# LayerNorm 2 on VectorE from PSUM, output projection in fp32, variance columns on ScalarE, one block scale

## The edit

- `y_norm` is dropped on ScalarE and GpSimd. VectorE does it in two stages: `y_gain` computes (y - mean) * gated gamma out of PSUM into the new buffer `y_u`, which has room for four tiles; `y_add` multiplies by the reciprocal root and adds the residual. `project_qk` of the next row now waits for `y_gain` (`u_ready`).
- For LayerNorm 2 the columns of the negated mean and of mean times root are dropped. For all three LayerNorms the variance-plus-epsilon column, and for LayerNorm 1 and 3 the negated mean, are now made by ScalarE instead of VectorE.
- The output projection takes oT and Wo in fp32, one product per 128 rows, instead of three passes of split parts; the splits of both operands are dropped (`attend` on ScalarE, `attend_low`, `set_wo`).
- Quantisation uses one scale per block for both the division and the multiplication, instead of two.
- The lists in `ORDER` are laid out anew for GpSimd, ScalarE, VectorE and TensorE (not shown).

```diff
@@ -197,13 +194,13 @@
         head_mask = sb("head_mask", [P, P])
         half_neg = sb("half_neg", [P, T])
         neg_one = sb("neg_one", [P, 1])
-        ds_scale = sb("ds_scale", [P, 2])
+        eps_ln = sb("eps_ln", [P, 2])
         rows = sb("rows", [P, R_END], F32R)
         caT = sb("caT", [P, KC, NB])
         bvT = sb("bvT", [P, KC, NB])
         wqk = [sb(f"wqk_{n}", [P, KC, 2 * D], F32R) for n in ("hi", "lo")]
...
@@ -274,7 +268,7 @@
 
 
         xq_m = sb("xq_m", [P, 2, XB])
-        xq_ds = sb("xq_ds", [P, 2, 2, XB])
+        xq_ds = sb("xq_ds", [P, 2, XB])
         xq_r = sb("xq_r", [P, 2, XB])
...
@@ -589,7 +577,11 @@
 
             def y_stats(b, pair):
 
-                normaliser(b, 2, ve2, nm2, rstd2, nmr2, 2, pair)
+                cols = slice(2 * pair, 2 * pair + 2)
+                reached(pool, "ve2_ready", b, 2, pair)
+                reached(pool, "x1_ready", b, T, 2 * pair + 1, T)
+                pool.tensor_tensor(rstd2[:, cols], ve2[:, cols], half_neg[:, cols],
+                                   ALU.pow).then_inc(S["rstd2_ready"], 1)
 
             def x1_stats(b, pair):
...
@@ -609,21 +601,6 @@
                 reached(pool, "qks_ready", b, T, t, 2)
                 pool.tensor_tensor(qk_prod[:, t % 2], f_qk[:, t, 0:D], f_qk[:, t, D:],
                                    ALU.mult).then_inc(S["prod_ready"], 1)
-
-            def y_norm(b, pair):
-
-                reached(pool, "g_bc_ready", b, 1, 0)
-                tiles = (2 * pair, 2 * pair + 1)
-                for t in tiles:
-                    reached(pool, "norm2_ready", b, T, t)
-                    reached(pool, "x1_ready", b, T, t, 2)
-                    pool.tensor_tensor(y_g[:, t % 2], y_n[:, t % 2], g_bc[:, 0:D], ALU.mult).then_inc(S["y_g_ready"], 1)
-                reached(pool, "norm3_ready", b, T, tiles[1], T)
-                reached(pool, "kept", b, 1, 0, 1)
-                for t in tiles:
-                    reached(pool, "y_g_ready", b, T, t)
-                    reached(pool, "xb_ready", b, T, t)
-                    pool.tensor_tensor(x1[:, t], y_g[:, t % 2], xb[:, t], ALU.add).then_inc(S["x1_ready"], 1)
 
             def modulate(b, t):
 
...
@@ -680,12 +657,37 @@
                 pool.tensor_tensor(y_out[:, t], f_o[:, t % 2], x1r[t], ALU.add).then_inc(S["out_ready"], 1)
 
             run("gpsimd", dict(
-                set_rows=set_rows, set_wo=set_wo, w_fit=w_fit, w_fill=w_fill, stats=stats, y_stats=y_stats,
-                x1_stats=x1_stats, shift=shift, project_qk=project_qk, y_norm=y_norm, modulate=modulate, x_fit=x_fit,
+                set_rows=set_rows, w_fit=w_fit, w_fill=w_fill, stats=stats, y_stats=y_stats,
+                x1_stats=x1_stats, shift=shift, project_qk=project_qk, modulate=modulate, x_fit=x_fit,
                 x_fill=x_fill, h_fit=h_fit, h_fill=h_fill, residual=residual))
 
         @block.scalar
         def _(act):
+            def moments(b, n, mv, ve, nm, eps, groups, k):
+
+                cols = slice(k * T // groups, (k + 1) * T // groups)
+                if b == 0 and n == 1:
+                    act.wait_ge(U["consts_ready"], 1)
+                reached(act, f"mv{n}_ready", b, T, cols.stop - 1)
+                reached(act, f"nmr{n}_ready", b, groups, k, groups)
+                act.activation(ve[:, cols], mv[:, cols, 1], ACT.Identity,
+                               bias=eps).then_inc(S[f"ve{n}_ready"], 1)
+                act.activation(nm[:, cols], mv[:, cols, 0], ACT.Copy, scale=-1.0).then_inc(S[f"nm{n}_ready"], 1)
+
+            def stats_join(b, _):
+                moments(b, 1, mv1, ve1, nm1, eps_ln[:, 0:1], 1, 0)
+
+            def y_join(b, pair):
+
+                cols = slice(2 * pair, 2 * pair + 2)
+                reached(act, "mv2_ready", b, T, 2 * pair + 1)
+                reached(act, "rstd2_ready", b, 2, pair, 2)
+                act.activation(ve2[:, cols], mv2[:, cols, 1], ACT.Identity,
+                               bias=eps_ln[:, 1:2]).then_inc(S["ve2_ready"], 1)
+
+            def x1_join(b, pair):
+                moments(b, 3, mv3, ve3, nm3, eps_ln[:, 0:1], 2, pair)
+
             def set_c(*_):
 
...
@@ -792,20 +789,6 @@
                 reached(act, "o_mm", b, KC, KC - 1, KC)
                 act.activation(wvs[0][:], qk_bank[1][:].rearrange("p (k e) -> p k e", k=KC),
                                ACT.Copy).then_inc(S["wvs_hi_ready"], 1)
-
-            def attend(b, n):
-
-                reached(act, "o_ready", b, KC, n)
-                reached(act, "y_mm", b, T, T - 1, T)
-                act.activation(oT[0][:, n], oT_f[:, n], ACT.Copy).then_inc(S["o_hi_ready"], 1)
-
-            def y_norm(b, pair):
-
-                reached(act, "nmr2_ready", b, 2, pair)
-                for t in (2 * pair, 2 * pair + 1):
-                    reached(act, "y_g_ready", b, T, t, 2)
-                    act.activation(y_n[:, t % 2], qk_bank[pair][:, t % 2 * D:(t % 2 + 1) * D], ACT.Identity,
-                                   bias=nmr2[:, t:t + 1], scale=rstd2[:, t:t + 1]).then_inc(S["norm2_ready"], 1)
 
             def modulate(b, t):
 
...
@@ -901,19 +885,10 @@
 
                 tiles = tiles_of(groups, k)
                 reached(dve, f"bn{n}_ready", b, T, tiles[-1])
-                reached(dve, f"nm{n}_ready", b, groups, k, groups)
+                reached(dve, "ve2_ready" if n == 2 else f"nm{n}_ready", b, groups, k, groups)
                 dve.memset(wait_pad[:, 2 * n - 2 + k:2 * n - 1 + k], 0.0)
                 for t in tiles:
                     dve.bn_aggr(mv[:, t], stat[:, t]).then_inc(S[f"mv{n}_ready"], 1)
-
-            def moments(b, n, mv, ve, nm, eps, groups, k):
...
@@ -924,9 +899,6 @@
 
             def stats_means(b, _):
                 means(b, 1, stat1, mv1, 1, 0)
-
-            def stats_join(b, _):
-                moments(b, 1, mv1, ve1, nm1, EPS_BLOCK_LN, 1, 0)
 
             def set_c(*_):
 
...
@@ -1113,15 +1085,9 @@
                 reached(dve, "o_mm", b, KC, n)
                 reached(dve, "rT_ready", b, KC, n)
                 reached(dve, "bvs_ready", b, 1, 0)
-                reached(dve, "o_lo_ready", b, KC, n, KC)
+                reached(dve, "y_mm", b, T, T - 1, T)
                 dve.scalar_tensor_tensor(oT_f[:, n], tr_bank[n][:], bvs[:, n:n + 1], rT[:, n], ALU.add,
                                          ALU.mult).then_inc(S["o_ready"], 1)
-
-            def attend_low(b, n):
-
-                reached(dve, "o_hi_ready", b, KC, n)
-                dve.tensor_tensor(oT[1][:, n], oT_f[:, n], oT[0][:, n].bitcast(F32),
-                                  ALU.subtract).then_inc(S["o_lo_ready"], 1)
 
             def y_stats(b, pair):
 
@@ -1135,8 +1101,26 @@
             def y_means(b, pair):
                 means(b, 2, stat2, mv2, 2, pair)
 
-            def y_join(b, pair):
-                moments(b, 2, mv2, ve2, nm2, EPS_ATTN_LN, 2, pair)
+            def y_gain(b, pair):
+
+                reached(dve, "g_bc_ready", b, 1, 0)
+                for t in (2 * pair, 2 * pair + 1):
+                    reached(dve, "mv2_ready", b, T, t)
+                    reached(dve, "x1_ready", b, T, t, T)
+                    dve.scalar_tensor_tensor(y_u[:, t], qk_bank[pair][:, t % 2 * D:(t % 2 + 1) * D], mv2[:, t, 0:1],
+                                             g_bc[:, 0:D], ALU.subtract, ALU.mult).then_inc(S["u_ready"], 1)
+
+            def y_add(b, pair):
+
+                tiles = (2 * pair, 2 * pair + 1)
+                reached(dve, "rstd2_ready", b, 2, pair)
+                reached(dve, "norm3_ready", b, T, tiles[1], T)
+                reached(dve, "kept", b, 1, 0, 1)
+                for t in tiles:
+                    reached(dve, "u_ready", b, T, t)
+                    reached(dve, "xb_ready", b, T, t)
+                    dve.scalar_tensor_tensor(x1[:, t], y_u[:, t], rstd2[:, t:t + 1], xb[:, t], ALU.mult,
+                                             ALU.add).then_inc(S["x1_ready"], 1)
 
             def x1_stats(b, pair):
 
...
@@ -1165,17 +1146,15 @@
                 reached(dve, "xq_m_ready", b, T, t)
                 reached(dve, "xq_r_ready", b, T, t, 2)
                 reached(dve, "xq_ready", b, T, t, 2)
-                dve.scalar_tensor_tensor(xq_ds[:, :, s].rearrange("p n t b -> p n (t b)"),
-                                         xq_m[:, s].rearrange("p t b -> p (t b)").unsqueeze(1).broadcast_to([P, 2, n * XB]),
-                                         MIN_MAX, ds_scale[:].unsqueeze(2).broadcast_to([P, 2, n * XB]), ALU.max,
-                                         ALU.mult).then_inc(S["xq_ds_ready"], n)
+                dve.tensor_scalar(xq_ds[:, s], xq_m[:, s], MIN_MAX, SCALE_DOWN[0], ALU.max,
+                                  ALU.mult).then_inc(S["xq_ds_ready"], n)
 
             def x_invert(b, t):
 
                 s = x_slots(b, t)
                 reached(dve, "xq_ds_ready", b, T, t)
                 reached(dve, "xq_v_ready", b, T, t, 2)
```

(86 more changed lines are left out.)

213 lines of the change are left out of this document (72 added, 141 removed).

## What the kernel has to compute

```python
def _L0_attn_ref(...):                       # x is the modulated LayerNorm 1
    q = (x @ Wq + bq) @ Wq2 + bq2; k = ...; v = ...      # 16 heads of 16
    q = jax.nn.elu(q) + 1.0; k = jax.nn.elu(k) + 1.0
    S = jnp.einsum('bhld,bhle->bhde', k, q)
    out = jnp.einsum('bhmd,bhde->bhme', v, S)
    qks = jnp.einsum('bhld,bhld->bhl', q, k) + EPS_QK
    out = (out / qks[..., None]) @ Wo + bo
    y = x + out
    mu, var = mean(y), var(y)
    return gamma * (y - mu) * jax.lax.rsqrt(var + EPS_LN) + beta    # LayerNorm 2

def fp4_quant_dequant(x):                    # blocks of 16
    scale = max(max(abs(xb)) / 6.0, 1e-12)
    return _GRID[searchsorted(_MID, abs(xb / scale))] * sign(xb) * scale

x: (32, 512, 256), hidden width 704, c: (32, 256)
sa, ca, ga, sb, cb, gb = silu(c) @ wmod
h = layernorm(x) * (1 + ca) + sa
x = x + ga * attn(h)                         # becomes x1
h = layernorm(x) * (1 + cb) + sb             # LayerNorm 3 in the kernel's names
hidden = silu(fp4(h) @ fp4(w_gate).T) * (fp4(h) @ fp4(w_up).T)
x = x + gb * (fp4(hidden) @ fp4(w_down).T)
```

## Where the time went without the edit

| | |
|---|---|
| time, median of 3 executions | 270.8 us (269.67 to 271.88) |
| profiled execution, its own time | 270.94 us |
| its span on the slowest core | 269.0 us |
| spans of the 8 cores | 265.4 to 269.0 us |
| PE busy (TensorE matmul) | 240.4 us, 89% |
| DVE busy (VectorE) | 219.4 us, 82% |
| POOL busy (GpSimd) | 199.2 us, 74% |
| ACT busy (ScalarE) | 138.5 us, 51% |
| DVE: low part of oT (L1123) | 8 x 868 ns |
| DVE: variance and mean columns (L915, L916), two tiles at a time | 16 x 169 ns, 16 x 350 ns |
| DVE: both block scales of the hidden values (L1229) | 15 x 395 ns |
| ACT: high part of oT (L800), normalised y (L807) | 8 x 625 ns, 16 x 564 ns |

### One profiled run, no edit

The page is one execution under the profiler, slowest core; times in us unless marked ns, Lnnn a source line. Parts: engine busy times, 40 slices in busy tenths (PEclk is TensorE's granted clock), DMA queues, the critical chain, the costliest instruction groups (busy, mean ns, idle before and its releaser), DMA issues.

```text
span 269.0 us, 4777 instructions; the slowest of 8 cores (265.4 to 269.0 us)
## 1 busy us (share of the span) xinstructions
PE 240.4 (89%) x1482; PEld 211.1 (78%) x1482; DVE 219.4 (82%) x498; ACT 138.5 (51%) x242; POOL 199.2 (74%) x237
## 2 busy tenths in 40 slices
PE   8689988697978998999999999998899779889984
PEld 7664677496667986898999889988899769779863
DVE  2467998965898999989999997998868797897862
ACT  2116466444676777655637865751544344345420
POOL 7324596575997788997699999696698979655561
PEclk9779999959999999999999999999999997999999
DMA  5995000200002000000200002000000002001102
GB/s 131 307 316 198 0 1 0 78 2 2 0 2 79 0 0 2 0 2 2 79 2 0 2 1 78 2 0 1 1 4 0 0 2 78 0 4 39 39 2 78
DMA packets 3488, 10.36 MB, mean 38 GB/s; under 512 B 644, under 2 KB 900, under 8 KB 3208
## 3 DMA queue, kind: packets, MB, share of 16 engines
q1 hardware_dynamic: 3464, 10.06, 11.5%
HBM read 7.96 MB, written 2.10 MB: 37 GB/s over the span
## 4 chain that ended last, share of the span: by engine, by line
PE 29%; issue 12%; POOL 7%; DVE 2%; ACT 1%; POOLq 0%; DVEq 0%; ACTq 0%
PE bank L1285 12%; PE bank L1573 7%; PE bank L1495 2%; PE bank L1425 2%; PE bank L1554 2%; POOL hq_v L661 2%; POOL y_out L680 2%; PE bank L1489 1%; POOL hq L670 1%; POOL h2m L633 1%; PE bank L1517 1%; POOL xq_v L644 1%; PE bank L1525 1%; DVE hq_t L1245 1%; DVE xq_t L1186 0%
## 5 line engine op out<-in xcount | busy, mean ns | idle before, releaser
L1285 PE MATMUL bank<-wgu_hi,tailT_hi 128*128 128x352 f32 x128 | 43.1, 337 | 1.7 <-ACT sg L872 1.3
L1285 PE MATMUL bank<-wgu_lo,tailT_hi 128*128 128x352 f32 x128 | 41.4, 324 | 0.0
L1285 PE MATMUL bank<-wgu_hi,tailT_lo 128*128 128x352 f32 x128 | 41.3, 323 | 0.0
L670 POOL TENSOR_TENSOR hq<-hq_t,hq_ds 128x704 f32<-128x704 f32 (+1 forms) x17 | 23.8, 1400 | 14.3 <-DVE hq_t L1252 14.2
L1285 PEld LDWEIGHTS bank<-wgu_hi,tailT_hi 128*128 128x128 f32 x128 | 24.0, 188 | 4.7 <-issue 2.6
L661 POOL TENSOR_TENSOR hq_v<-hh,hq_r 128x704 f32<-128x704 f32 (+1 forms) x17 | 22.8, 1346 | 6.3 <-DVE hq_r L1238 6.1
L530 POOL TENSOR_TENSOR rstd<-ve,half_neg 128x2 f32<-128x2 f32 (+1 forms) x20 | 18.2, 910 | 10.6 <-DVE ve L915 10.6
L872 ACT ACTIVATE sg<-bank 128x352 f32<-128x352 f32 x32 | 14.8, 461 | 19.2 <-PE bank L1285 19.0
L1285 PEld LDWEIGHTS bank<-wgu_lo,tailT_hi 128*128 128x128 f32 x128 | 24.1, 188 | 0.1
L1285 PEld LDWEIGHTS bank<-wgu_hi,tailT_lo 128*128 128x128 f32 x128 | 24.0, 188 | 0.0
L863 ACT ACTIVATE tailT_hi<-bank 128x512 fp32r<-128x512 f32 (+1 forms) x18 | 9.9, 549 | 24.1 <-PE bank L1525 20.0
(11 more groups left out here) (208 smaller groups left out, 815.0 us busy)
## 6 DMA issues: line engine op xcount, KB each, us to landing
x_in<-in_x SPq DMA_DIRECT2D x4, 512.0 KB, 3.3
out<-y_out SPq DMA_DIRECT2D x7, 256.0 KB, 2.1
gu_x<-in_gate_up_raw SPq DMA_DIRECT2D x2, 512.0 KB, 8.4
qk_w<-in_qk_pack SPq DMA_DIRECT2D x1, 1024.0 KB, 10.3
m_rest<-in_mod_rest SPq DMA_DIRECT2D x1, 1024.0 KB, 14.1
v_w<-in_v_pack SPq DMA_DIRECT2D x1, 768.0 KB, 16.1
dn_x<-in_down_raw SPq DMA_DIRECT2D x1, 704.0 KB, 17.5
m_first<-in_mod_first SPq DMA_DIRECT2D x1, 512.0 KB, 7.3
```

What stands on the lines that cost most here:

```text
L670: pool.tensor_tensor(blocks(hq[:, t % 2, c]), blocks(hq_g[:, c]), spread(hq_ds[:, t % 2, 1, g]), ALU.mult).then_inc(S["hq_ready"], 1)
L1285: last = pe.matmul(out_, a, w, start=n == 0, stop=n == len(pairs) - 1)
```

## A guess before measuring

TensorE was taken to set the pace from 75 us almost to the end. From 270.8 us, 7.5 us of closed gaps came off and 2.2 us of fp32 cost were added: 265.5 us, range 261 to 271.

## Timing with the edit

New time over old: 0.9615, so faster.

The changed kernel takes 259.99 us as a median (259.22 to 261.35), the kernel before 270.48 us in the same comparison. The ratio is 0.9615 with a 95% interval of 0.9572 to 0.9657: 10.5 us faster, twice the 5.3 us that were forecast. The profiled execution has a span of 259.5 us on the slowest core, and the eight spans lie between 253.4 and 259.5 us. The ratios in this document leave out the executions in which the cores of one die, or of both, ran at a lower granted clock and took some per cent longer, and where a kernel had no others, only its cores with the usual clock are compared.

What follows compares the result with a forecast made beforehand.

Steps and rivals of the forecast that it cites:

- GpSimd loses 24 us, VectorE ends about level, ScalarE below: LayerNorm 2: GpSimd loses 11.9 + 12.1 us, VectorE takes 32 instructions but ends about level, ScalarE ends below its present load.
- The path from the statistics to x1 gets shorter: LayerNorm 2: only one VectorE pass is left behind the power, so x1 comes sooner; no separate size given.
- The fp32 projection costs TensorE 0.14 us a tile, 2.2 us: Output projection: two fp32 matmuls, 0.90 us, replace six split ones, 0.76 us; +0.14 us in 16 tiles, 2.2 us.
- Only the gaps that were read, the start and the drain can give time back: Whole kernel: TensorE sets the pace from 75 us almost to the end, so only its gaps yield gain, 7.5 us.
- 1.5 us from 60 to 75 us: Stretch from 60 to 75 us: 1.5 us of TensorE's 3.2 us idle time would be gained.
- 2 us from 75 to 126 us: Stretch from 75 to 126 us: 2 us would be gained.
- 4 us around the last batch row: Around the last batch, 200 to 225 us (3.6 us idle) and the drain: 4 us would be gained.
- none in the middle: Middle of the kernel: no gain, as TensorE idles only 0.2 us of the 24 from 126 to 150 us.
- The gap of 3.6 us at 200 to 225 us would partly close: Stretch from 200 to 225 us: TensorE's 3.6 us idle of 25 is counted, with the drain, towards 4 us of gain.
- The way to the other side: VectorE, 22.1 us of 24 busy, becomes late: nothing gained, 0.1 us lost per tile, 274.6 us; slower by over 1% 0.12.
- the three stretches that were read: TensorE's idle time read in three windows: 60 to 75 us 3.2 us, 126 to 150 us 0.2 us, 200 to 225 us 3.6 us.

Runs made afterwards that it cites:

- the control kernel: The changed kernel with the three-pass output projection and its splits put back and the lists behind the set-up fitted again; ratio 1.0413 against the kernel before.

## Looking back

### Why the prediction was wrong

The direction was right and the size half of what was measured: 5.3 us were forecast, 10.5 us came.

The main cause of the 10.5 us is that TensorE's idle time between 45 and 200 us of the span fell from 11.2 to 3.5 us a core, and that took the moved work and the new order lists together. GpSimd lost 24 us of products and sums to 15.5 us of VectorE passes, VectorE was paid back with the split and the columns, and the order lists were laid out for just this load. Two runs show that the changed kernel lives on both halves. With 32 idle products put back on GpSimd alone it took 14.0 us more and its idle time in that stretch went back to 11.4 us. With the old lists under the changed code it took 22.6 us more (idle time 15.1 us). The relief is not enough alone: LayerNorm 2 moved to VectorE under the old lists made the kernel before 8.7 us slower. Only the fp32 projection was seen to carry a gain of its own: alone in the kernel before it brought 2.6 us. How the other 8 us are to be divided between the moved work and the lists stays open, but for one gap: 2.3 us of idle time from 45 to 60 us went with TensorE's new list, which puts two transpositions of the weights between the attention and the projection. The gap is there in all four kernels with the old order, at 2.8 to 2.9 us, and at 0.5 to 1.1 us where the new order stands. The variance columns on ScalarE and the single block scale were not tried alone. Whether lists laid out as well for the old work would have come as far was tried with lists fitted by small moves, and the control kernel came out 13 us slower by the fit itself, so it is not answered.

Point by point:

- *GpSimd loses 24 us, VectorE ends about level, ScalarE below.* Right: GpSimd 199.2 to 169.0 us, VectorE 219.4 to 217.3, ScalarE 138.5 to 131.1.
- *The path from the statistics to x1 gets shorter.* Right: for the first pair of tiles on core 4 it takes 4.9 us from the start of the power to x1 written before, and 2.5 us after.
- *The fp32 projection costs TensorE 0.14 us a tile, 2.2 us.* Right in size: 0.15 us a tile, 2.4 us. But it was booked as a pure cost; as a part it is a gain of 2.6 us. TensorE had not waited for the split itself (0.1 us of idle time before the projection). But VectorE's low part of oT, 1.73 us long at 185 us, stood before an operation that TensorE waited for, and without the split the idle time from 175 to 200 us falls from 2.0 to 0.3 us.
- *Only the gaps that were read, the start and the drain can give time back: 1.5 us from 60 to 75 us, 2 us from 75 to 126 us, 4 us around the last batch row, none in the middle.* This is the step that failed. The two stretches that it sized came out near it: 1.1 us of idle time went from 60 to 75 us and 2.3 us from 75 to 126 us. But two gaps had no term: 45 to 60 us, where 2.8 us became 0.5, and 175 to 200 us, where 2.0 us became 0.3, 4.0 us together. And after 200 us, where 4 us of gain were put, the idle time fell by 0.9 us. The middle had been called free of gaps from one window (126 to 150 us), and the gap at 175 us lies behind it.
- *The same by milestones.* Take the transpositions of the hidden tiles, 16 in a kernel, as the median of the cores. The first came 4.9 us earlier (98.7 to 93.8 us), and up to the fourth another 0.3 us was gained. From the fourth to the ninth 62.6 us became 57.2 us, and from the ninth to the last 63.2 us became 62.3 us. The new list of TensorE does a tile of the output projection (1.3 us) before the fourth instead of behind it, and half a tile of the down projection (1.4 us) behind the ninth instead of before it; a small stage of 0.4 us went the other way. With that taken out the gain is about 6 us up to the fourth milestone (134 us before), 3 us from there to the ninth, where the forecast had only the fp32 cost, and 2 us from there to the end, where it had put 4 us.
- *The gap of 3.6 us at 200 to 225 us would partly close.* It did not: 4.2 us idle on the slowest core after the change, and 3.7 us before and after in the mean of the cores. There TensorE waits for the quantised tiles (1.1 us for xq and 0.8 us for hq on the slowest core), whose path (GpSimd, ScalarE, VectorE, GpSimd) the change leaves nearly as it is.
- *The way to the other side: VectorE becomes the late engine, 274.6 us.* This is what the moved work does without its lists: 279.2 us by the ratio for LayerNorm 2 alone, 282.7 us by that for all parts. The lists decided that it did not happen here. The forecast gave the new lists no term at all, in neither direction.

### What to carry to other kernels

When five engines run fixed lists, moving work changes which entry each engine stands before, and a list laid out for another load can cost more than the move brings: here the same moved code was 22.6 us apart under two sets of lists. So the worth of a part can't be read from undoing it in place; striking entries out is fair, adding them is not. And read TensorE's idle time over the whole span, per stretch and with its releasers, before calling the rest free of gaps: the three stretches that were read left out 45 to 60 and 175 to 200 us, where 4.0 us of idle time went.

### What the runs showed of the hardware

VectorE's pass with its tensors in SBUF stretches while GpSimd computes, the one that reads PSUM doesn't. Both passes of LayerNorm 2 in the run with idle products on GpSimd (ns: least, median, most, all from the view of the tile on core 3):

```profile
L1121 DVE SCALAR_TENSOR_TENSOR y_u<-bank,mv,g_bc x16: 452/476/485, 63.5 to 220.1; 128x256 f32<-128x256 f32 x16
L1133 DVE SCALAR_TENSOR_TENSOR x1g<-y_u,rstd,xb x16: 477/830/1334, 67.0 to 227.8; 128x256 f32<-128x256 f32 x16
```

and the second pass in the changed kernel, where GpSimd has less to do:

```profile
L1122 DVE SCALAR_TENSOR_TENSOR x1g<-y_u,rstd,xb x16: 471/480/1618, 66.4 to 208.2; 128x256 f32<-128x256 f32 x16
```

The median goes from 480 to 830 ns with the load on GpSimd. The pass out of PSUM stays at 476 ns, also when the products run beside it: on core 1 a pair of it took 0.88 us from 60.64 us on, and the products started at 60.86 us. The Trainium skill, page "SBUF — State Buffer", section "SBUF: two separate sides", says that VectorE and GpSimd share one pair of SBUF ports under an exclusive lock, taken by a GpSimd operation or by a VectorE operation with two SBUF inputs (by the latter only against a GpSimd operation that reads SBUF), and that whoever comes second waits. The trace agrees, with the 830 ns beside the 480 ns, in that the pass with two SBUF inputs takes longer and the one with an input in PSUM does not. In the kernel before, the low part of oT, which also has two SBUF inputs, took 1.73 us instead of 0.68 when it started 0.21 us behind a GpSimd product, and it ended 0.55 us after that product did. This is a second way in which load on GpSimd reaches VectorE, beside a VectorE operation that waits for a late product of GpSimd.
